# Four loops of a two-layer attention kernel written out, and the experts' first product transposed

### Which function is being tuned?

```python
x = x + tanh(g_xattn[0]) * L0_xattn(layernorm(x), ctx, mask, bias)   # 16 heads of 8
x = x + tanh(g_ffn[0])   * L0_ffn(layernorm(x))                      # ternary weights, gelu
x = x + tanh(g_xattn[1]) * L1_xattn(layernorm(x), ctx)               # 16 heads of 64
x = x + tanh(g_ffn[1])   * L1_ffn(layernorm(x))                      # top-1 of 8 experts

def L1_ffn(x):                      # n = 4096 tokens, W1 8x128x512, W2 8x512x128
    probs = softmax(x @ w_gate + b_gate)
    e, p = argmax(probs), max(probs)
    h = relu(x @ W1[e] + b1[e])
    return (h @ W2[e] + b2[e]) * p
```

### Which lines change?

All rounds of all stages are written out, with constants in place of registers for rounds, slots and most waits; the registers that hold an expert or a row of a block stay. In the expert stage the first product is turned round: ScalarE copies the expert's first weights to a fixed place, four 128-column pieces of them are the stationary operand, and the rows move. The product comes out transposed, so the four transposes go, the second product follows one round later instead of two, and the bias is a column for each 128 outputs (`b1_col`, loaded early) in place of a row spread over all partitions (`b1_t`, loaded after the second attention). The core of the diff:

```diff
-def staged_slots(eng, n, body):
-    for it in range(-1, 4):
-        body(it, it // 4, it % 4)
-    turns = (n - 1) // 4
-    with eng.Fori(1, turns) as turn:
-        for k in range(4):
-            body(turn * 4 + k, turn, k)
-    for it in range(4 * turns, n + 2):
+def staged_slots(n, body):
+    for it in range(-1, n + 2):
         body(it, it // 4, it % 4)
...
+            with nc.allow_non_contiguous_dma(reason="the experts' first biases laid along partitions"):
+                sp.dma_start(b1_col[:], b1.rearrange("e (c p) -> p e c", p=128)).then_inc(late_in, 16)
...
-            sp.wait_ge(c["p_pe"], NB * B)
-            sp.dma_start(b1_t[:], bcast(b1.rearrange("e m -> (e m)"), 128)).then_inc(late_in, 16)
...
             def expert(it, use, slot):          # TensorE
                 if live(it, BLOCKS):
-                    e = pe.value_load(block_e[0:1, bass.ds(it, 1)], min_val=0, max_val=E - 1)
                     pe.wait_ge(ex["xT"], it + 1)
-                    at_least(pe, ex["hid"], it - 1)
-                    pe.matmul(bank[par][:, 0:M], rowT[:, par, :], w1_t[:, bass.ds(e * M, M)], start=True, stop=True
-                              ).then_inc(ex["up_pe"], 1)
+                    pe.wait_ge(ex["w1"], it + 1)
+                    at_least(pe, ex["pre"], it - 1)
+                    for n in range(MC):
+                        mm = pe.matmul(bank[par][:, n * 128:n * 128 + 128], w1_own[:, par, n * 128:n * 128 + 128],
+                                       rowT[:, par, :], start=(n == 0), stop=(n == MC - 1), skip_group_check=True)
+                    mm.then_inc(ex["up_pe"], 1)
...
-                if live(prv, BLOCKS):
-                    pe.wait_ge(ex["hid"], prv + 1)
-                    at_least(pe, ex["hidT"], prv - 1)
-                    for n in range(MC):
-                        mm = pe.transpose(bank[2 + npar][:, n * 128:n * 128 + 128], hid[:, npar, n * 128:n * 128 + 128],
-                                          ident[:])
-                    mm.then_inc(ex["t_pe"], 1)
...
             def expert(it, use, slot):          # ScalarE
...
                     act.copy(rowT[:, npar, :], bank[4 + npar][:, 0:128]).then_inc(ex["xT"], 1)
-                if live(prv, BLOCKS):
-                    act.wait_ge(ex["t_pe"], prv + 1)
-                    at_least(act, ex["y_pe"], prv - 1)
-                    act.activation(hidT[:, npar, :, :].rearrange("p c l -> p (c l)"), bank[2 + npar][:], ACT.Relu
-                                   ).then_inc(ex["hidT"], 1)
+                    e = act.value_load(block_e[0:1, bass.ds(nxt, 1)], min_val=0, max_val=E - 1)
+                    act.copy(w1_own[:, npar, :], w1_t[:, bass.ds(e * M, M)]).then_inc(ex["w1"], 1)
+                if live(it, BLOCKS):
+                    act.wait_ge(ex["pre"], it + 1)
+                    at_least(act, ex["y_pe"], it - 1)
+                    act.activation(hidT[:, par, :, :], pre[:, par, :, :], ACT.Relu).then_inc(ex["hidT"], 1)
...
             def expert(it, use, slot):          # VectorE
...
-                    dve.tensor_tensor(hid[:, par, :], bank[par][:, 0:M],
-                                      b1_bc[:, bass.ds(e, 1), :].rearrange("p o m -> p (o m)"), ALU.add).then_inc(ex["hid"], 1)
+                    dve.tensor_tensor(pre[:, par, :, :], bank[par][:, 0:M].rearrange("p (c l) -> p c l", c=MC),
+                                      b1_col[:, bass.ds(e, 1), :].rearrange("p o c -> p (o c)").unsqueeze(2)
+                                      .to_broadcast([128, MC, 128]), ALU.add).then_inc(ex["pre"], 1)
```

More of the change, by code:

```diff
@@ L46, in capped, with staged, staged_quads @@
     return min(value, n) if isinstance(value, int) else value
-def staged(eng, n, body, ahead=1):
-    end = (n - ahead) // 2
-    for it in range(max(-ahead, -2), 4):
+def staged(n, body, ahead=1):
+    for it in range(max(-ahead, -2), n + 2):
         body(it, it // 2, it % 2)
[L56 to L66, removed]
-        body(it, it // 4, it % 4)
-    with eng.Fori(first, last) as turn:
-        for k in range(4):
-            body(turn * 4 + k, turn, k)
-    for it in range(4 * last, n + behind):
-        body(it, it // 4, it % 4)
-def staged_slots(eng, n, body):
-    for it in range(-1, 4):
-        body(it, it // 4, it % 4)
-    turns = (n - 1) // 4
-    with eng.Fori(1, turns) as turn:
-        for k in range(4):
-            body(turn * 4 + k, turn, k)
-    for it in range(4 * turns, n + 2):
+def staged_quads(n, body, ahead, behind):
+    for it in range(-ahead, n + behind):
+        body(it, it // 4, it % 4)
+def staged_slots(n, body):
+    for it in range(-1, n + 2):
         body(it, it // 4, it % 4)
@@ L181, in build @@
         o1T = sb("o1T", [128, C1, L])
-        b1_t = sb("b1_t", [128, E * M])
-        sc = b1_t[:, 0:2 * H * S].rearrange("l (p h s) -> l p h s", p=2, h=H)
+        sc = sb("sc", [L, 2, H, S])
         mx = sb("mx", [L, 2, H])
@@ L191, in build @@
         gel2 = work[:, 0:F]
-        hid = work[:, 0:2 * M].rearrange("l (p m) -> l p m", p=2)
+        pre = work[:, 0:2 * M].rearrange("p (a c l) -> p a c l", a=2, c=MC)
         hidT = work[:, 2 * M:4 * M].rearrange("p (a c l) -> p a c l", a=2, c=MC)
@@ L212, in build @@
         bg_bc = sb("bg_bc", [128, E])
-        b1_bc = b1_t[:].rearrange("p (e m) -> p e m", e=E)
+        b1_col = sb("b1_col", [128, E, MC])
         b2_bc = sb("b2_bc", [128, E, D])
@@ L236, in build @@
         block_row = sb("block_row", [1, BLOCKS], I32)
-        scratch = proj_t[:, 0:4 * D]
+        scratch = proj_t[:, 0:4 * D + 2 * M]
         rowT = scratch[:, 0:2 * D].rearrange("p (a l) -> p a l", a=2)
         y2 = scratch[:, 2 * D:4 * D].rearrange("p (a d) -> p a d", a=2)
+        w1_own = scratch[:, 4 * D:4 * D + 2 * M].rearrange("d (a m) -> d a m", a=2)
         r_stats = sb("r_stats", [L, 6])
@@ L288, in build @@
         placed = [[sem(f"placed{p}{n}") for n in range(2)] for p in range(2)]
-        ex = {n: sem("m_" + n) for n in ("xT_pe", "xT", "up_pe", "hid", "t_pe", "hidT", "y_pe", "y2", "y", "idle")}
+        ex = {n: sem("m_" + n) for n in ("xT_pe", "xT", "w1", "up_pe", "pre", "hidT", "y_pe", "y2", "y", "idle")}
         x_in = [sem(f"x_in{n}") for n in range(4)]
@@ L385, in _ @@
             sp.dma_start(sorted_rows[SPARE:SPARE + 128, :], blank[:]).then_inc(blanked, 16)
-            with sp.Fori(1, B // 2 - 1) as pair:
+            for pair in range(1, B // 2 - 1):
                 load_seq(pair * 2, 0)
@@ L409, in _ @@
             load_ctx(1, 1)
-            with sp.Fori(1, B // 2) as pair:
+            for pair in range(1, B // 2):
                 load_ctx(pair * 2, 0)
                 load_ctx(pair * 2 + 1, 1)
-            sp.wait_ge(c["p_pe"], NB * B)
-            sp.dma_start(b1_t[:], bcast(b1.rearrange("e m -> (e m)"), 128)).then_inc(late_in, 16)
             sp.wait_ge(ro["tails"], 1)
@@ L442, in load_rows @@
                                  ).then_inc(x_in[late_slot], 16)
[L444 to L449, removed]
+            for it in range(BLOCKS + 2):
                 load_rows(it, it // 4, it % 4)
@@ L564, in _ @@
             pool.wait_ge(bo_set, 1)
-            staged(pool, B, attn0, ahead=3)
+            staged(B, attn0, ahead=3)
             powers_of_var(f, 1, True)
@@ L577, in ffn_rms @@
                     powers_of_var(c, 0, False)
-            staged(pool, B, ffn_rms)
+            staged(B, ffn_rms)
             powers_of_var(c, 1, False)
@@ L636, in _ @@
             pool.wait_ge(ro["tables"], 16)
-            staged_quads(pool, B, attn1, ahead=4, behind=5)
+            staged_quads(B, attn1, ahead=4, behind=5)
             out_rows = out.rearrange("b l d -> (b l) d")
             def store_rows(it, use, slot):
-                old = it - 2
-                oslot = (slot + 2) % 4
+                old = it - 1
+                oslot = (slot + 3) % 4
                 if live(old, BLOCKS):
@@ L654, in store_rows @@
                                             ).then_inc(rows_out[oslot], 16)
-            staged_slots(pool, BLOCKS, store_rows)
+            staged_slots(BLOCKS, store_rows)
             for n in range(4):
@@ L772, in _ @@
             pe.wait_ge(bo_set, 1)
-            staged(pe, B, attn0, ahead=3)
+            staged(B, attn0, ahead=3)
             pe.wait_ge(a["x"], B)
@@ L802, in ffn0 @@
                     mm.then_inc(f["t_pe"], 1)
-            staged(pe, B, ffn0)
+            staged(B, ffn0)
             def attn1(it, turn, slot):
@@ L984, in _ @@
             pe.wait_ge(before_set, 1)
-            staged_quads(pe, B, attn1, ahead=4, behind=5)
+            staged_quads(B, attn1, ahead=4, behind=5)
             pe.wait_ge(ro["seen"], B)
@@ L992, in expert @@
             def expert(it, use, slot):
-                nxt, prv, old = it + 1, it - 1, it - 2
+                nxt, prv = it + 1, it - 1
                 par = slot % 2
@@ L1006, in expert @@
                     pe.transpose(bank[4 + npar][:, 0:128], rows_n[:, nslot, :], ident[:]).then_inc(ex["xT_pe"], 1)
```

(63 more changed lines are left out.)

### What does the profiler show before the change?

How to read it: one execution, slowest core, us unless ns; L and a number is a source line. 1 busy time by engine, 2 the same in 40 slices (tenths; PEclk the granted TensorE clock), 3 DMA queues, 4 the chain that set the end, 5 groups by cost and what they waited for, 6 DMA issues and landing times.

```text
span 956.5 us, 28894 instructions
## 1 busy us (share of the span) xinstructions
PE 849.0 (89%) x8588; PEld 675.6 (71%) x8589; DVE 714.1 (75%) x1906; ACT 547.4 (57%) x1191; POOL 487.1 (51%) x818
## 2 busy tenths in 40 slices
PE   0599999999986997799999999999999997299995
PEld 0276666666664775689988989998989986166663
DVE  3599999999984776398888888888888885244442
ACT  1277777777763554476666667666676764023231
POOL 2377888888873224043445544445455553234443
PEclk9999999999997999799999999999999999599998
DMA  6366566666544000000000000000000002222221
GB/s 181 103 151 153 151 155 156 154 152 160 151 125 117 0 0 0 11 8 6 19 17 19 17 7 12 16 16 16 16 16 14 13 13 100 81 64 68 65 70 25
DMA packets 107044, 62.59 MB, mean 65 GB/s; under 512 B 77529, under 2 KB 102620, under 8 KB 106864
## 3 DMA queue, kind: packets, MB, share of 16 engines
q1 hardware_dynamic: 103488, 55.59, 22.0%
q0 software_dynamic: 2784, 6.33, 1.9%
q10 hardware_dynamic: 720, 0.00, 0.0%
HBM read 54.38 MB, written 7.97 MB: 65 GB/s over the span
## 4 chain that ended last, share of the span: by engine, by line
PE 63%; DVE 17%; issue 10%; POOL 3%; DMA 2%; SPq 2%; ACT 2%; DVEq 1%; POOLq 0%; ACTq 0%
PE bank L879 6%; PE bank L849 5%; PE bank L710 5%; PE bank L825 4%; PE bank L1001 4%; DVE b_t L1333 4%; PE bank L851 4%; PE bank L850 4%; PE bank L1012 3%; PE bank L844 3%; PE bank L699 3%; DVE mx L1517 3%; PE bank L784 3%; PE bank L903 3%; PE bank L793 3%
## 5 line engine op out<-in xcount | busy, mean ns | idle before, releaser
L559 POOL TENSOR_TENSOR b_t<-b_t,rden 128x480 f32<-128x480 f32 x128 | 125.2, 991 | 205.6 <-DVE rden L1310 205.5
L533 POOL TENSOR_TENSOR b_t<-b_t,mx 128x480 f32<-128x480 f32 x128 | 126.2, 986 | 47.1 <-DVE mx L1339 47.1
L1137 ACT COPY prT<-bank 120x512 f32<-120x512 f32 x128 | 68.9, 590 | 100.8 <-PE bank L844 100.8
L1071 ACT ACTIVATE b_t<-b_t 128x480 f32<-128x480 f32 x128 | 78.1, 612 | 58.5 <-POOL b_t L533 58.4
L1333 DVE TENSOR_TENSOR b_t<-bank,w_t 128x480 f32<-128x480 f32 x128 | 83.0, 648 | 15.0 <-PE bank L699 10.0
L1520 DVE TENSOR_TENSOR b_t<-bank,mx 128x480 f32<-128x480 f32 x128 | 84.3, 658 | 12.8
L849 PE MATMUL bank<-xcT_hi,w_hi 128*128 128x256 f32 (+1 forms) x256 | 79.9, 312 | 8.1 <-DVE r_lg L1549 2.8
L1517 DVE TENSOR_REDUCE mx<-bank 128x4 f32<-128x480 f32 x128 | 83.2, 650 | 3.4 <-PE bank L825 3.4
L1339 DVE TENSOR_REDUCE mx<-b_t 128x4 f32<-128x480 f32 x128 | 83.1, 649 | 2.4
L1305 DVE TENSOR_REDUCE den<-b_t 128x4 f32<-128x480 f32 x128 | 81.7, 638 | 0.5 <-ACT b_t L1143 0.5
L1143 ACT ACTIVATE b_t<-b_t 128x480 f32<-128x480 f32 x128 | 77.6, 609 | 1.9 <-DVE b_t L1520 1.5
(11 more groups left out here) (232 smaller groups left out, 2167.6 us busy)
## 6 DMA issues: line engine op xcount, KB each, us to landing
w_t<-in_fside_Bx16xSxS SPq DMA_DIRECT2D x128, 240.0 KB, 2.7
ctx_tok<-in_ctx SPq DMA_DIRECT2D x64, 60.0 KB, 1.8
work<-sorted_rows SPq DMA_DIRECT2D x39, 65.0 KB, 1.8
work<-sorted_rows SPq DMA_DIRECT2D x39, 64.0 KB, 1.8
xs<-in_x SPq DMA_DIRECT2D x32, 64.0 KB, 2.3
w_t<-in_L_ffn_W SPq DMA_DIRECT2D x1, 2048.0 KB, 9.0
b_t<-in_L_ffn_b SPq DMA_DIRECT2D x1, 2048.0 KB, 7.5
mask_i<-in_mask_Bx1xSxS_ik SPq DMA_DIRECT2D x32, 60.0 KB, 1.8
```

The costliest lines, as they stand in the source:

```text
L533: pool.tensor_tensor(s, s, mx[:, par, HB * j:HB * j + HB].unsqueeze(2).to_broadcast([L, HB, S]), ALU.subtract).then_inc(a["shifted"], 1)
L559: pool.tensor_tensor(p, p, rden[:, par, HB * j:HB * j + HB].unsqueeze(2).to_broadcast([L, HB, S]), ALU.mult).then_inc(s["normed"], 1)
```

### How long did it take before?

| What | Value |
|---|---|
| Time, median of 3 runs (lowest to highest) | 957.75 us (956.49 to 958.29) |
| The profiled execution: its time, its span | 958.29 us, 956.5 us |
| Busy share of the span: PE, PEld, DVE, ACT, POOL | 89%, 71%, 75%, 57%, 51% |
| Mean granted clock of TensorE | 0.962 |
| Instructions profiled | 28,894 |
| Instruction queues, moved | 0.48 and 0.19 MB |
| "Issue" in the chain that ended last | 10% of the span |
| Second attention, one round of those written out ahead of the loop | 12.62 to 12.65 us |
| First feed-forward: one round; its four 128-column products | 2.29 to 2.43 us; 0.93 us |
| ScalarE, copy of 120x512; copy of 128x128 | 590 ns; 265 ns |
| SyncE, one row load to the next where nothing holds it | 1.11 us |
| Last VectorE operation of the expert stage; end of the span | 946.79 us; 956.5 us |

### What was predicted before the run?

The prediction took TensorE to bound the expert stage, with a new ring through ScalarE setting the changed round. Expert stage 17, first attention 6 and second attention 6 us summed to 29 us saved: 929 us, range 917 to 942.

### Faster or slower?

New time over old: 0.9835, so faster.

| | Before | After |
|---|---|---|
| Median of 4 runs (lowest to highest) | 957.83 us (956.49 to 958.29) | 941.30 us (941.06 to 943.67) |
| Ratio, 95% interval | | 0.9835 (0.9817 to 0.9854) |
| The profiled execution: its time, its span | 958.29 us, 956.5 us | 943.67 us, 941.6 us |

A forecast was written before the change was run, and what follows sets the result against it.

The forecast's parts named there:

- the 17 us forecast for the expert stage: Expert stage: rounds falling from 2.84 to 2.4 us give back 0.44 us in each of 39 rounds, 17 us.
- the right ring: Expert stage: row transpose, row copy, register load, weights copy, next first product; some 2.35 to 2.45 us a round.
- about 0.5 for the hops and the load: Expert stage: time between engines plus ScalarE's register load in each round, about 0.5 us.
- The product (0.94 forecast): Expert stage: first product as four static 128-column pieces, 0.94 us; such pieces took 0.93 in the first feed-forward.
- the copies (0.87 forecast): Expert stage: two ScalarE copies per round, rows 0.27 us and the expert's weights 0.60 us.
- TensorE's own work: Expert stage: without the four transposes (0.44 us) and loop issue (0.41), TensorE's work falls to about 2.15 us a round.
- the floor of 2.22: Expert stage: SyncE's two row loads, 1.11 us each, let no round be shorter than 2.22 us.
- 0.41 us once in four rounds: Expert stage: TensorE's issue time at the loop's turn, 0.41 us once in four rounds, removed by the change.
- First attention, forecast 6 us: First attention: a looped pair at 15.18 us against 14.69 written out, 0.5 for each of 12 turns, 6 us gained.
- First feed-forward, forecast nothing: First feed-forward: rounds go at 2.34 us with or without the loop, so no gain.
- Second attention, forecast 6 us: Second attention: rounds 8 to 27 took 258.5 us looped, 252.8 at the written-out pace of 12.64; 6 us gained.
- Code loading, the way to a slower end: Newly written-out rounds: instruction-fetch stalls in one of eight could lose 55 us, ending near 984; chance of slower 0.04.

### Why was the prediction wrong?

The direction was right, and the time lies at the slow edge of the range, but 29 us were forecast and 16.5 came. The whole measured gain is from writing the rounds out: with the loops written out and the expert round left as it was, the kernel took 939.42 us (17.7 below the kernel before); with the transposed product as well it took 941.30. The transposed product, which was to bring most of the 17 us forecast for the expert stage, brought none on top.

**Expert stage, forecast 17 us, measured 5.9: the step that failed.** The prediction named the right ring (row transpose, two copies on ScalarE with a register load between them, next first product) and mis-sized it: it allowed "about 0.5 for the hops and the load" and reckoned with 2.4 us a round. The trace of the new kernel shows 2.62: 0.97 from the product's start to the row transpose, 0.31 from there to the first copy, 0.27 and 0.62 for the copies, 0.36 between them and 0.10 back. The product (0.94 forecast) and the copies (0.87 forecast) were sized about right. The term that was too small is the rest: transpose, hops and load took 0.77 us in place of some 0.6 (0.12 for the transpose, 0.5 for the others), and the register load by itself is dear: with it moved out of the ring most rounds took 2.16, 0.46 less.

The product's own row in the timeline is 1.13 us long, but the transpose starts before its modelled end. The feed-forward product from which the 0.94 was read has a row of 1.10, and there too the next operation starts 0.94 after it (timeline of TensorE, kernel before):

```profile
363.06 1.10 PE L793 MATMUL bank<-ffn_t,proj_t 128*128 128x128 f32 x8
364.00 0.60 PE L800 MATMUL bank<-ident,proj_t 128*128 128x128 f32 x4
```

Of the 11 us that are missing, the ring's 0.22 over 35 rounds makes about 8; the remainder is four rounds that were counted too many (39, where 35 rounds changed their pace), an old round of 2.81 in place of 2.84, and a longer start.

Moving nothing but ScalarE's register load ahead of its wait for the row transpose took the round from 2.62 to 2.23 us and the kernel from 941.30 to 926.80. With the weights copy moved there too it took 924.84. So the ring holds the round of the change, and not TensorE's own work, which the prediction put at 2.15 and which is seen at 2.06 in some rounds once the ring is open. The mean then stays at 2.23 to 2.27 us: SyncE's two row loads, 1.11 us each, follow each other with hardly a wait, so the floor of 2.22 that the prediction named seems to come into force only there; no run tested it.

The Trainium skill, Perfetto Trace Analysis, "Per-engine timelines", says that an instruction which the sequencer handles alone waits for its semaphores in the sequencer, which reads the next instruction only afterwards. The trace agrees: a register load written behind the wait leaves 0.36 us between the copies, one written ahead of it leaves none.

**What the old round costs without its loop.** The prediction charged the loop 0.41 us once in four rounds, 0.10 a round, since that was the issue piece in the chain. Writing out alone took the old round from 2.81 to 2.60 us, because idle time of the weight loads ahead of each first product went too: 0.32 us a block in the loop and 0.08 written out. That is why the new round, at 2.62, is no gain: it is set against 2.60, and not against the 2.74 that 2.84 less 0.10 would leave. The new start is 3.5 us longer (2.1 of it in three turns of the ring at a granted clock of 0.50 to 0.79, 1.3 ahead of the first product) and the end, with one round less to drain, 2.8 us shorter.

**First attention, forecast 6 us.** Right: a pair went from 15.18 to 14.60 us, and the stage ended 5.5 us earlier, although two of its rounds took 8.14 and 7.79 us, with a wait for a load of input rows. **First feed-forward, forecast nothing:** 1.2 us (rounds of 2.30 us in place of 2.31 and 2.37).

**Second attention, forecast 6 us: too much.** From the end of the feed-forward to the first row load 2.3 us came back (3.3 with writing out alone). The prediction compared the loop's 258.5 us, a slow first round of 14.96 us among them, with rounds of 12.64, and so took the slow round for the price of entering the loop. It is there after the change as well, at 15.32 us, without any loop: a VectorE operation that takes 0.34 us elsewhere took 2.52 before and 2.70 after.

**Code loading, the way to a slower end.** It did not come: the instruction queues moved 1.65 MB in place of 0.67, and most rounds of the first attention ran at 7.30 us, the pace of the rounds that had been written out before.

### What carries over to other kernels?

Before an operation is traded for a copy on another engine, write down the ring that the copy closes, with a size of its own for each hop and each register load, and ask which of its members needs nothing from the ring: here a register load could go ahead of the wait, which alone was worth 14.5 us, and with a copy of weights beside it 16.5. When two changes are made together, price each against the kernel with the other one in it; the transposed product looked like a gain only against rounds still slowed by their loop. A piece of "issue" at a loop's turn is not all that a loop costs: look also at the idle time ahead of each operation within a round.

### What did the runs show of the hardware?

A VectorE operation took eight times as long beside a run of GpSimd's work. Kernel after, timelines of VectorE and of GpSimd:

```profile
473.77 0.34 DVE L1264 TENSOR_SCALAR xn<-xs,mean_all,scale_all 128x128 f32<-128x128 f32 x1
...
486.33 2.70 DVE L1264 TENSOR_SCALAR xn<-xs,mean_all,scale_all 128x128 f32<-128x128 f32 x1
```

```profile
486.00 0.98 POOL L589 DMA_INDIRECT sorted_rows<-stage,place  x1 [0.30 <-issue]
486.98 1.95 POOL L532 TENSOR_TENSOR sc<-sc,rden 128x480 f32<-128x480 f32 x2
```

The long one ends at 489.03, just after GpSimd's two products at 488.93. Of the same operation's rows in this trace only two others lie beside such GpSimd products: one took 0.86 us and ended at 411.92, just after its product at 411.85, and one took 0.37. The Trainium skill, SBUF — State Buffer, "SBUF: two separate sides", says that VectorE in some modes and GpSimd share a pair of ports which one of them holds for a whole instruction while the other is blocked. The trace agrees in when the two long ones end, though the longest began 0.65 us before the first product. No run here took GpSimd's work away, so the cause is argued and not shown.
